# Two-layer graph attention: where the weight rows, the first Sqrt table, the centred rows and the first layer's column sum are made

## The diff under test

- The five weight vectors are each loaded to one partition. Two TensorE products with a column of ones spread them over the 128 partitions in PSUM, and ScalarE copies them to their places. The load of `W` of the second layer has a semaphore of its own, and six loads are still what the adjacency loads wait for.
- ScalarE runs one small Sqrt ahead of the statistics and turns its first adjacency block (`compare(0)`) before the real Sqrt, not after it.
- VectorE centres the first pair at once, then makes the widened columns of `wx0`; those of `bias0` follow after the eighth pair, and those of the second layer in the loop over pairs, after the seventh. TensorE waits for `wx0` at the first projection only.
- The sum of all rows of `hx` in the first layer was 32 f32 products with a matrix of ones. Now GpSimd adds the pairs as they are made, 16 additions of 128 x 256, and TensorE adds the two halves with two products, at the fourth chunk. `scale_rows` waits for GpSimd's additions in place of the products.

```diff
+        ps_rows = [ps[:, 2 * BANK:2 * BANK + 4 * D], ps[:, 3 * BANK:3 * BANK + 2 * DH + 1]]
...
-            nc.gpsimd.memset(colsum[:, :], 0.0).then_inc(colsum_steps, 1)
-            pool.wait_ge(colsum_steps, 1)
+            nc.gpsimd.memset(pair_sum[:, :, :], 0.0).then_inc(pair_steps, 1)
...
-            pool.wait_ge(beta_in, 16)
+            pool.wait_ge(rows_made, 5)
             for s in range(2):
                 pool.dma_start(flat(xb[:, s]), x_v[:, s]).then_inc(xb_in[s], 16)
+            for t in range(NT):
+                pool.wait_ge(h0_made, t + 1)
+                pool.wait_ge(pair_steps, t + 1)
+                nc.gpsimd.tensor_tensor(pair_sum[:, :, :], pair_sum[:, :, :], hx[:, 2 * t:2 * t + 2, 0:D], ALU.add)\
+                    .then_inc(pair_steps, 1)
+            pool.wait_ge(colsum_read, 1)
+            nc.gpsimd.memset(colsum[:, :], 0.0).then_inc(colsum_steps, 1)
+            pool.wait_ge(colsum_steps, 1)
...
-            act.dma_start(wx1[:, 0:D], w1).then_inc(w_in, 16)
-            act.dma_start(att_row, w_att.partition_broadcast(P)).then_inc(w_in, 16)
-            act.dma_start(a1_row, a1.rearrange("n o -> (n o)").partition_broadcast(P)).then_inc(w_in, 16)
-            act.dma_start(bias0[:, 0:D], b_fc.partition_broadcast(P)).then_inc(w_in, 16)
-            act.dma_start(batt[:, :], b_att.partition_broadcast(P)).then_inc(w_in, 16)
-            act.dma_start(bet, beta.partition_broadcast(P)).then_inc(beta_in, 16)
+            for at, n, vector in ((ROW_ATT, 2 * D, w_att), (ROW_FC, D, b_fc), (ROW_BETA, D, beta),
+                                  (ROW_A1, 2 * DH, a1.rearrange("n o -> (n o)")), (ROW_B, 1, b_att)):
+                act.dma_start(weight_rows[:, at:at + n], vector.partition_broadcast(1)).then_inc(w_in, 16)
+            act.dma_start(wx1[:, 0:D], w1).then_inc(w1_in, 16)
...
+            nc.scalar.activation(columns[:, 6:7], eps[:, :], ACT.Sqrt).then_inc(sqrt_table, 1)
+            act.wait_ge(rows_spread, 2)
+            for to, of in ((att_row, ps_rows[0][:, 0:2 * D]), (bias0[:, 0:D], ps_rows[0][:, 2 * D:3 * D]),
+                           (bet, ps_rows[0][:, 3 * D:4 * D]), (a1_row, ps_rows[1][:, 0:2 * DH]),
+                           (batt, ps_rows[1][:, 2 * DH:2 * DH + 1])):
+                nc.scalar.activation(to, of, ACT.Copy).then_inc(rows_made, 1)
+            compare(0)
             act.wait_ge(aggr_made, 7)
             nc.scalar.activation(std[:, :], mv[:, :, 1], ACT.Sqrt, bias=eps[:, :]).then_inc(std0_made, 1)
-            compare(0)
...
-            dve.wait_ge(w_in, 16 * 6)
-            dve.wait_ge(consts, 5)
-            att = att_row.rearrange("p (k d) -> p k d", k=2)
-            for to, w in zip(by_att, (wx0, bias0)):
-                nc.vector.tensor_tensor(to, w[:, 0:D].unsqueeze(1).to_broadcast([P, 2, D]), att, ALU.mult)\
-                    .then_inc(wx_products, 1)
-            nc.vector.tensor_tensor(
-                by_a1, wx1[:, 0:D].rearrange("p (h d) -> p h d", d=DH).unsqueeze(1).to_broadcast([P, 2, HEADS, DH]),
-                a1_row.rearrange("p (k d) -> p k d", k=2).unsqueeze(2).to_broadcast([P, 2, HEADS, DH]),
-                ALU.mult).then_inc(wx_products, 1)
-            dve.wait_ge(wx_products, 3)
-            nc.vector.tensor_reduce(wx0[:, D:E0], by_att[0], AX, ALU.add)
-            nc.vector.tensor_reduce(bias0[:, D:E0], by_att[1], AX, ALU.add)
-            nc.vector.tensor_reduce(wx1[:, D:E1].rearrange("p (k h) -> p k h", k=2), by_a1, AX, ALU.add)\
-                .then_inc(wx_made, 1)
-            for t in range(NT // 2):
+            def centre(t):
                 for B in (2 * t, 2 * t + 1):
                     last = nc.vector.tensor_scalar(xin[:, B, :], xin[:, B, :], mv[:, B, 0:1], 0.0,
                                                    ALU.subtract, ALU.max)
                 last.then_inc(cent_made, 2)
+
+            centre(0)
+            dve.wait_ge(w_in, 16 * 6)
+            dve.wait_ge(rows_made, 5)
+            att = att_row.rearrange("p (k d) -> p k d", k=2)
+            nc.vector.tensor_tensor(by_att[0], wx0[:, 0:D].unsqueeze(1).to_broadcast([P, 2, D]), att, ALU.mult)\
+                .then_inc(wx_products, 1)
+            centre(1)
+            dve.wait_ge(wx_products, 1)
+            nc.vector.tensor_reduce(wx0[:, D:E0], by_att[0], AX, ALU.add).then_inc(wx_made, 1)
+            for t in range(2, NT // 2):
+                centre(t)
+            nc.vector.tensor_tensor(by_att[1], bias0[:, 0:D].unsqueeze(1).to_broadcast([P, 2, D]), att, ALU.mult)\
+                .then_inc(wx_products, 1)
+            dve.wait_ge(wx_products, 2)
+            nc.vector.tensor_reduce(bias0[:, D:E0], by_att[1], AX, ALU.add).then_inc(bias_made, 1)
             dve.wait_ge(std0_made, 1)
             nc.vector.reciprocal(rstd[:, :], std[:, :]).then_inc(rstd0_made, 1)
             dve.wait_ge(rstd0_made, 1)
-            dve.wait_ge(wx_made, 1)
+            dve.wait_ge(bias_made, 1)
...
             first_block = {1: 1, 3: 2, 5: 3}
+            def score_weights():
+                dve.wait_ge(w1_in, 16)
+                nc.vector.tensor_tensor(
+                    by_a1, wx1[:, 0:D].rearrange("p (h d) -> p h d", d=DH).unsqueeze(1).to_broadcast([P, 2, HEADS, DH]),
+                    a1_row.rearrange("p (k d) -> p k d", k=2).unsqueeze(2).to_broadcast([P, 2, HEADS, DH]),
+                    ALU.mult).then_inc(wx_products, 1)
+                dve.wait_ge(wx_products, 3)
+                nc.vector.tensor_reduce(wx1[:, D:E1].rearrange("p (k h) -> p k h", k=2), by_a1, AX, ALU.add)\
+                    .then_inc(wx1_made, 1)
+
             for t in range(NT):
                 scaled(t, t % 2)
+                if t == 6:
+                    score_weights()
                 if t % 2 and t // 2 in first_block:
                     compare(0, first_block[t // 2])
...
-                dve.wait_ge(colsum_read, c + 1)
+                dve.wait_ge(pair_steps, 1 + (c + 1) * (CH // 2))
...
-                    dve.wait_ge(colsum_read, NCH)
+                    dve.wait_ge(colsum_read, 1)
...
-            pe.wait_ge(wx_made, 1)
+            pe.wait_ge(w_in, 16 * 6)
+            for to, at, n in ((ps_rows[0], 0, 4 * D), (ps_rows[1], ROW_A1, 2 * DH + 1)):
+                nc.tensor.matmul(to, ones[0:1, :], weight_rows[:, at:at + n], start=True, stop=True)\
+                    .then_inc(rows_spread, 1)
             for t in range(NT + 1):
                 if t < NT:
                     flip(t, t % 2, lambda k: xin[:, 2 * t + k, :], t - 1)
                 if t > 0:
+                    if t == 1:
+                        pe.wait_ge(wx_made, 1)
                     if t > 2:
                         pe.wait_ge(h0_made, t - 2)
                     project(t - 1, (t - 1) % 2, wx0, E0)
...
-            def add_columns(c):
-                for B in range(c * CH, (c + 1) * CH):
-                    last = nc.tensor.matmul(ps_colsum, ones[:, :], hx[:, B, 0:D], start=(B == 0), stop=(B == NB - 1))
-                last.then_inc(colsum_read, 1)
-
-            add_columns(0)
             pe.wait_ge(max_one, 1)
             nc.tensor.matmul(ps[:, 7 * BANK:7 * BANK + 1], ones[0:1, :], small[0:1, 2:3],
                              start=True, stop=True).then_inc(max_all, 1)
-
-            for c in range(1, NCH):
-                add_columns(c)
...
+                if c == 3:
+                    pe.wait_ge(pair_steps, NT + 1)
+                    for k in range(2):
+                        last = nc.tensor.matmul(ps_colsum, ones[:, :], pair_sum[:, k, :], start=(k == 0), stop=(k == 1))
+                    last.then_inc(colsum_read, 1)
```

More of the change, by code:

```diff
@@ L107, in gnn_two_layers @@
         a1_row = part(arena_b, 20224, [2 * DH], f32)
+        ROW_ATT, ROW_FC, ROW_BETA, ROW_A1, ROW_B = 0, 2 * D, 3 * D, 4 * D, 4 * D + 2 * DH
+        weight_rows = part(arena_a, 36864, [640], f32)[0:1, :]
         by_att = [part(arena_b, 20480 + n * 1024, [2, D], f32) for n in range(2)]
@@ L162, in gnn_two_layers @@
         diag4 = sb("diag4", [HEADS, HEADS], f32)
+        pair_sum = bd[:, :, :, :].rearrange("p h j k -> p (h j k)").rearrange("p (k d) -> p k d", d=D)
         colsum = bd[:, :, :, :].rearrange("p h j k -> p (h j k)")[:, 0:D]
@@ L283, in gnn_two_layers @@
         o_x1 = [sem(f"o_x1_{k}") for k in range(2)]
-        beta_in = sem("beta_in")
+        w1_in = sem("w1_in")
+        pair_steps = sem("pair_steps")
+        rows_spread = sem("rows_spread")
+        rows_made = sem("rows_made")
+        sqrt_table = sem("sqrt_table")
+        bias_made = sem("bias_made")
+        wx1_made = sem("wx1_made")
         x1_beta = sem("x1_beta")
@@ L1462, in project_rows @@
                     pe.wait_ge(h0_made, NT)
+                    pe.wait_ge(wx1_made, 1)
                 project(NT + s, 0, wx1, E1)
```

## The program it belongs to

```python
h = jnp.maximum(_layernorm(x, axis=-1), 0.0)
x = x + _L0_gnn_ref(h, adj, W_fc, b_fc, w_att, b_att)
h = jnp.maximum(_layernorm(x, axis=-1), 0.0)
x = x + _L1_gnn_ref(h, adj, W, a, gamma, beta)

# layer 0: one head
H = X @ W_fc + b_fc
scores = (H @ w_att[:d])[:, None] + (H @ w_att[d:])[None, :] + b_att
scores = jnp.where(A > 0, scores, NEG_INF)
alpha = jax.nn.softmax(scores, axis=1)
return alpha @ H

# layer 1: four heads, leaky ReLU on the scores, softmax over the neighbours,
# then gamma * (out - mu) * rsqrt(var + eps) + beta
```

## Where the time went without the edit

| | us |
|---|---|
| median of 3 runs | 674.35 (672.95 to 675.8) |
| the profiled execution, its own time | 674.07 |
| its span | 672.3 |
| TensorE matmul busy | 611.2 (91%) |
| VectorE busy | 552.7 (82%) |
| ScalarE busy | 503.4 (75%) |
| GpSimd busy | 169.1 (25%) |

### Profiler output for the unedited kernel

The page is one execution under the profiler, slowest core; times in us unless marked ns, Lnnn a source line. Parts: engine busy times, 40 slices in busy tenths (PEclk is TensorE's granted clock), DMA queues, the critical chain, the costliest instruction groups (busy, mean ns, idle before and its releaser), DMA issues.

```text
span 672.3 us, 22434 instructions
## 1 busy us (share of the span) xinstructions
PE 611.2 (91%) x9998; PEld 531.5 (79%) x9998; DVE 552.7 (82%) x950; ACT 503.4 (75%) x446; POOL 169.1 (25%) x216
## 2 busy tenths in 40 slices
PE   0799999999999995799999999999999999999980
PEld 0775666666666663799999999999999999999970
DVE  4886765654665567998999999999999999999987
ACT  0785554555464558699899999799998899997942
POOL 1000022211322223221432333332324223412220
PEclk9999999999999997899999999999999999999995
DMA  6875699899899710686786884895895877868863
GB/s 220 338 277 208 230 421 385 317 350 365 318 336 344 278 64 24 155 162 132 179 169 157 157 166 122 159 191 127 168 180 129 166 151 170 167 140 175 169 156 105
DMA packets 31711, 138.31 MB, mean 206 GB/s; under 512 B 3840, under 2 KB 8832, under 8 KB 22144
## 3 DMA queue, kind: packets, MB, share of 16 engines
q0 software_dynamic: 15360, 54.53, 41.3%
q1 hardware_dynamic: 15248, 81.93, 32.2%
q10 hardware_dynamic: 1008, 0.43, 0.3%
HBM read 82.28 MB, written 4.26 MB: 129 GB/s over the span
## 4 chain that ended last, share of the span: by engine, by line
PE 59%; DVE 23%; ACT 8%; DMA 4%; issue 4%; SPq 0%; DVEq 0%; ACTq 0%
PE ps L1530 29%; PE ps L1452 23%; DVE arena_a L935 5%; ACT arena_a L698 4%; PE ps L1410 4%; DMA arena_a<-adjT 3%; DVE arena_a L925 2%; DVE arena_b L1132 2%; PE ps L1394 2%; ACT arena_b L698 2%; DMA arena_b<-in_x_dram 2%; DVE arena_b L935 1%; DVE arena_b L1120 1%; DVE cent_hT L1198 1%; DVE arena_a L1120 1%
## 5 line engine op out<-in xcount | busy, mean ns | idle before, releaser
L1530 PE MATMUL ps<-arena_b,arena_a 128*128 128x99 bf16 x6144 | 290.1, 208 | 9.6 <-DVE arena_a L935 4.4
L1530 PEld LDWEIGHTS ps<-arena_b,arena_a 128*128 128x128 fp8e4 x6144 | 279.9, 98 | 13.8 <-issue 5.5
L698 ACT ACTIVATE arena_a<-arena_a,nsj 128x2048 int8<-128x2048 f32 x130 | 249.7, 1992 | 15.2 <-PE ps L1530 15.1
L1452 PE MATMUL ps<-arena_b,adjT 128*128 128x388 bf16 x1024 | 174.4, 327 | 1.5 <-DVE arena_b L898 1.5
L1452 PEld LDWEIGHTS ps<-arena_b,adjT 128*128 128x128 fp8e4 x1024 | 99.0, 97 | 67.8 <-issue 1.8
L596 ACT ACTIVATE adjT<-ps 128x1024 uint16<-128x1024 uint16 x64 | 62.4, 1020 | 92.8 <-PE ps L1410 92.7
L935 DVE TENSOR_TENSOR arena_a<-arena_a,adjT 128x1024 uint32<-128x1024 uint32 x96 | 116.9, 1228 | 12.2 <-ACT arena_a L698 7.3
L543 POOL DMA_DIRECT2D arena_a<-adjT x80 | 78.2, 978 | 136.4 <-PE ps L1530 136.4
L1530 PE MATMUL ps<-arena_b 128*128 128x99 bf16 x2048 | 101.0, 207 | 1.6 <-issue 1.2
L1530 PEld LDWEIGHTS ps<-arena_b 128*128 128x128 fp8e4 x2048 | 94.3, 97 | 2.3 <-issue 1.7
L698 ACT ACTIVATE arena_b<-arena_a,nsj 128x2048 int8<-128x2048 f32 x48 | 92.4, 1991 | 0.0
(11 more groups left out here) (161 smaller groups left out, 477.6 us busy)
## 6 DMA issues: line engine op xcount, KB each, us to landing
arena_a<-in_adj_dram SPq DMA_DIRECT2D x64, 1024.0 KB, 7.3
arena_a<-adjT POOLq DMA_DIRECT2D x80, 512.0 KB, 6.2
arena_a<-si_rows SPq DMA_DIRECT2D x8, 1024.0 KB, 4.5
arena_b<-adjT POOLq DMA_DIRECT2D x16, 512.0 KB, 5.5
arena_b<-in_x_dram SPq DMA_DIRECT2D x4, 512.0 KB, 7.6
arena_b<-in_x_dram POOLq DMA_DIRECT2D x16, 128.0 KB, 6.2
x_rows<-arena_b POOLq DMA_DIRECT2D x16, 128.0 KB, 2.8
arena_a<-x_rows SPq DMA_DIRECT2D x2, 1024.0 KB, 5.8
```

Of the source, the lines that this page charges most:

```text
L698: return nc.scalar.activation(unit_i8[slot(u)][:, :, p], srow[g], ACT.Sign, scale=-1.0, bias=nsj[:, h, 2 * n + p:2 * n + p + 1])
L1452: last = nc.tensor.matmul(ps_l0[s % 2][B % 2], adj_f8[:, J // 2, B * P:(B + 1) * P, J % 2], v0[:, J, :], start=(J == 0), stop=(J == NB - 1))
L1530: return nc.tensor.matmul(ps_acc[:, n // 2, at:at + W1], unit_f8[slot(u)][:, n * P:(n + 1) * P, p], v1[:, group].rearrange("q s c -> q (s ...
```

## Measured

New time over old: 0.9889, so faster.

The changed kernel takes 667.02 us (median of 4 runs, 666.83 to 667.45), the kernel before beside it 674.75 us (4 runs). The ratio is 0.9889, with a 95% interval from 0.9867 to 0.9912: faster by 1.1%. The profiled execution took 667.04 us, with a span of 665.3 us, 7.0 us shorter than the span before.

A forecast was written before the change was run, and what follows sets the result against it. The prediction took the chain of waits, a serial start before TensorE's nearly gapless aggregation, as the bound. Savings of 3.5 + 2.5 - 0.5 + 1.1, or 6.6 us, less 0.7 us, gave 668.4 us, range 665.2 to 671.9 us.

The forecast's parts named there:

- the start: Serial stretch before TensorE's first-layer aggregation, up to its third chunk at 52.19 us; forecast to shorten by 5.9 us.
- the loads: Before VectorE's statistics: with one row for each weight vector, x comes without the 3.49 us stop, about 3.5 us sooner.
- table load and new order: Before the first projection: ScalarE's table load and block go ahead of statistics, weight products leave centring; 2.5 less 0.5 us.
- column sum: After the loop: the column sum's first products leave the chain of the largest score, saving 1.09 us, counted as 1.1.
- the discount: At the aggregation's start: TensorE, idle without the column sum, may begin at the slow pace; 0.7 us off as an average.
- discount of 0.5 us for late adjacency data: Before the first projection: the first adjacency block may land only as the statistics end, costing some 0.5 us.
- The claim that GpSimd's additions hold nothing up: In the loop over pairs: additions at 0.727 us each follow pairs about 1 us apart, so no delay.

## Afterwards

### Why the prediction came out right, and where its steps were wrong

The time of 667.02 us lay in the forecast range of 665.2 to 671.9 us and 1.4 us below the forecast 668.4 us. But it was right in part by luck, as two errors offset each other: the start gave 4.0 us where 5.9 were forecast, and 3.0 us came from a place that the forecast did not name. The start alone would have ended near 670.3 us, still inside the range. Of the start's terms one came out (the loads: forecast 3.5, measured 3.9 us), two brought next to nothing (table load and new order: 2.0 forecast; column sum: 1.1), and the discount was too large (0.7 forecast, 0.2 measured).

**The main cause, first part: the lighter weight loads.** Spreading the weight rows by TensorE, and nothing else of the change, brought the kernel from 674.4 to 670.8 us and moved the second layer's first product by 3.9 us; the whole change moves it by 4.0 us. The forecast had named this mechanism: the broadcast loads of the weight vectors stood beside the loads of x, and VectorE's statistics waited 3.49 us for a quarter of x. It put the gain at 3.5 us. The statistics ended 4.1 us sooner (16.30 to 12.22 us). The queue that carries the weight loads had 1008 packets before and 298 after. No run here tells whether their number or their size held x up.

**The main cause, second part: where TensorE's instruction loads fall.** The second layer became 3.0 us shorter (381.3 to 378.3 us) with the same instructions. The change removes 56 product records ahead of it. With 56 unused one-column products put at the very start, where TensorE waits anyway, the changed kernel took 671.4 us and the second layer 382.4 us. With 128 of them it was back at 667.7 us, and 378.3 us for the second layer. With 72 in the kernel before (56 + 72 = 128) that kernel fell from 674.2 to 670.0 us, its second layer also to 378.3 us. A time that rises with 56 and returns with 128 is no cost of the work itself, nor of the number of instructions; it goes by their place within a period of about 128 products. The profile of the kernel before gives 253 TensorE instructions for each instruction load, or 127 products with their weight loads. The Trainium skill, page "Runtime: NRT & Kernel Launch", section "Instruction fetch mechanics", states that instructions come in blocks of 256 by a queue of their own and that crossing a block is mostly hidden. The period agrees. Most of the 63 loads from 283 to 655 us are hidden here as well, but not all: in the kernel before four of them show as stops, and 3 to 4 us depend on where the loads fall. TensorE's idle time shows what is lost: stops in the middle of a unit (1.2 us) and waits for late adjacency additions (1.5 us), both absent after the change. The stops are waits for instructions: in five kernels that differ in what stands ahead of the second layer they come ahead of the same product records, counted from the kernel's start (3209, 5253, 7297, 9341), and each ends 1.3 to 1.5 us after an instruction load has landed. The late additions come where an instruction load began 2.4 to 4.9 us ahead (14 of 15 places) and at none of the 17 like places without one. By what path a load delays an addition is open.

**The step that counted the table load and the new order at 2.0 us net was wrong.** They made the first projection 1.2 us earlier (17.50 to 16.28 us, with the column products left on TensorE), and at the end of the loop nothing was left of it (33.49 to 33.43 us). TensorE's faster pace did not come sooner with the loop: four projection instructions took 0.87 us at first and 0.46 us later, and the loop that began earlier did four rounds at the slow pace and not three, some 0.4 us. (In the changed kernel's own execution it was three; the point of this step varies from one execution to the next.) The second layer's score weights, moved from the front into the loop, also put 0.34 + 0.42 us of VectorE on the chain there. In the front they had cost nothing, since ScalarE's block was the longer path. The forecast's discount of 0.5 us for late adjacency data was right in kind: ScalarE waited 1.52 us for it.

**The step that counted the column sum at 1.1 us was wrong too.** It took the 1.09 us of the first eight product records off the chain of the largest score whole, but the score was known only 0.73 us sooner with the sum on GpSimd than on TensorE (36.16 to 35.43 us). VectorE's maximum over the row had run beside these products; without them TensorE waited 0.37 us for it. The 0.73 us then went into the two products that add the halves (0.44 us on the chain) and the slow start of the aggregation (0.2 us). With and without the move the products behind the fourth chunk begin at 51.49 us. The claim that GpSimd's additions hold nothing up came out only in the sum. In the dense stretch they took 1.04 us, not 0.73 us, and a block of VectorE beside them 1.7 us, not 1.2 us; yet the loop ended no later than with the sum on TensorE (33.99 and 34.08 us). The Trainium skill, page "SBUF — State Buffer", section "A bandwidth-pool intuition that's wrong (but worth ruling out)", says that GpSimd and a two-port operation of VectorE exclude each other. The longer times on both sides agree in kind. Each lost 0.3 to 0.5 us and not the other's whole length, which an operation that waits for the rest of a running one would lose too; no run here tells that from sharing. The move pays only by the 56 product records that it takes out of the instruction stream, and that is chance: another count can give nothing.

**The discount of 0.7 us for a slow TensorE was right in kind and too large.** TensorE was busy for only 1.39 us from 35 to 40 us, and the granted clock was 0.50 from 40 to 45 us, that is 1.2 GHz and not 2.4. The first eight products took 2.75 us; at the full clock eight such products took 1.48 us. With 20 unused products in that gap TensorE was busy for 4.95 us and the clock stayed at 1.00, but the chain won only 0.2 us, because VectorE makes the chunks no faster.

### What to carry to other kernels

A change that adds or removes instructions early on can move a long, dense stretch behind it by more than its own effect. Before a small gain or loss is put down to an edit, compare the duration of the stretches that it does not touch, and repeat the run with a few unused instructions more, up to one whole instruction load. Broadcast loads of small vectors beside a load that the first engine waits for are worth a trial with one row and a product instead; here that gave 3.9 us. A saving ahead of a loop counts only if the loop's own pace lets it through. Work taken off a chain gives back only what no other engine was doing beside it.

### What the runs showed of the hardware that was not expected

- The second layer's duration in eight profiled executions ran from 378.3 to 382.9 us with the same instructions. The three kernels whose product records differ by none or by 128 (the changed kernel, the same with 128 unused products, the kernel before with 72) all have 378.3 us.
- Adding 56 one-column products to the changed kernel, which take 1.65 us in idle time, costs 4.4 us. Where the loads fall well, the runs also scatter less: 666.83 to 667.45 us for the changed kernel (4 runs), 667.22 to 668.09 us with 128 unused products (4) and 669.92 to 670.23 us for the kernel before with 72 (4), against 672.54 to 675.36 us for 17 runs of the kernel before.
- A stop for instructions moves through the work when instructions are added ahead of it, and keeps its number in the stream: product record 3209, then every 2044 records. TensorE starts again 1.3 to 1.5 us after the load has landed.
- Twenty f32 products in a gap kept the granted clock at 1.00 from 40 to 45 us, where it had been 0.50; that was worth 0.2 us.
